# A pair stream in which the second turn stands ahead of the values, and two sums that move to the end of VectorE's step

## The chip, the core and the metric

The kernel runs on one core of a Trainium2 chip. A core has TensorE (matrix products and transposes, called PE in the rows, its weight loads PEld), VectorE (DVE), ScalarE (ACT), GpSimd (POOL) and SyncE (SP), each with an instruction queue of its own that is worked off in order; they meet through semaphores. The metric is the device time of one execution in microseconds; the runs of before are told by their median.

## What is computed

The reference is a stack of four layers over x (4 batches, 256 rows, 128 columns), all in float32. Each layer is an attention and a feed-forward part, both added to x. The change touches the three attentions that this kernel runs as one stream:

```python
x = x + _L0_xattn_ref(_layernorm(x, axis=-1), ctx_1024, ctx_1024, mask, w_q, w_k, w_v, w_o)   # 16 heads of 64
x = x + _L0_ffn_ref(_layernorm(x, axis=-1), wqkv, q_scale, k_scale, wo, ...)                   # local attention + gated MLP, 2 layers, 8 heads
x = x + _L1_xattn_ref(ctx_1024, _layernorm(x, axis=-1), mask, ...)                             # 16 heads, 512 keys
...
# inside local attention, for q and k of every head:
q = l2norm(q) * qs
k = l2norm(k) * ksc
q, k = rotary_xpos(q, k)
attn = jax.nn.softmax(where(mask, -big, q @ k.T * 8), axis=-1)
out = attn @ v
```

For every pair of heads that means: scores, the masked maximum, exponentials and their sums, the division by the sums, a transposition of the probabilities, and their product with the values. In local attention the squared norms of q and k must be summed first (`ssq`), and a reciprocal root of them is multiplied in.

## The kernel before

`attention_layers` puts three classes behind one another in one stream of steps: `FirstCross` (32 pairs of heads), a pause of two steps, `LocalLayers` (8 slots, that is 4 batches times 2 layers, of 4 pairs each), a pause of two steps, `SecondCross` (64 steps: a pair of heads for 128 queries). `PairAttention` holds what all pairs have in common, and a step s does different stages of different pairs, on four engines:

- VectorE masks the scores of pair s and takes the maximum (L287), copies the second turn of pair s-2 from PSUM to SBUF (L262) and inverts sums (L270).
- ScalarE takes the exponentials of pair s (L242), copies the output of pair s-3 out (L251), and copies the first turn of pair s-1 (L262).
- GpSimd multiplies the probabilities with the inverted sums (L307).
- TensorE, in `PairAttention.pe`: `pe_turn(2s-3)` transposes the probabilities of the second head of pair s-2 (L199; called turn A from here on), `pe_turn(2s-2)` those of the first head of pair s-1 (turn B), `pe_values` multiplies pair s-3 with its values (L211), `pe_scores` makes the scores of pair s+1 (L187).

Between these stages `between(s, part)` calls, for part 0, 1 and 2, the pieces of the three classes: projections, and in LocalLayers everything else of the layer. Which piece stands in which step is written out by hand. In LocalLayers `run` goes through a table of (step, part, piece) in its order, and a piece is due for slot i when s - step = 4 i. So the four steps of a slot differ, and I call a run through them a round; round i is the one in which slot i is projected, i = 0 overlaps the end of FirstCross.

The pieces of LocalLayers that the text needs: on TensorE `project_qk` (L591), `project_v` (L600), `turn_qk` (L612), `hidden` (L651), `project_mlp` (L659); on ScalarE `copy_v` (L708); on VectorE `sum_squares` for two tiles (L792), `norms_in`, which writes `veps` (L796) from the sums, and `multiply` (L845), the gated product that `project_mlp` waits for; on GpSimd `add_sin` (L756). In FirstCross: the output projection (L415) and the value projection (L405). In SecondCross: the key, value and query projections (L960, L979, L968) and the output projection (L992).

A turn waits for GpSimd's multiplies of its unit (`normed`) and for the copy that empties its PSUM bank: ScalarE's for turn B, VectorE's for turn A. Values wait for both copies of their pair and for the output copy of the pair before. ScalarE's copy of a turn waits for the turn, and stands behind the output copy in ScalarE's queue.

Of the kernel before, what the change touches and what calls it, by code (L numbers as in the profile page):

```python
# [140 lines left out]
class PairAttention:  # L141
# [73 lines left out]
    def pe(self, nc, pe, between, first, steps, before_scores, before_values):  # L215
        for s in range(first, steps):
            if self.has((2 * s - 3) // 2):
                self.pe_turn(nc, pe, 2 * s - 3)
            between(s, 0)
            if self.has(s - self.LAG):  # L220
                before_values(s - self.LAG)
                self.pe_values(nc, pe, s - self.LAG)
            between(s, 1)
            if self.has(s - 1):
                self.pe_turn(nc, pe, 2 * s - 2)
            if self.has(s + 1):
                before_scores(s + 1)
                self.pe_scores(nc, pe, s + 1)
            between(s, 2)
# [286 lines left out]
class LocalLayers:  # L516
# [246 lines left out]
    def dve(self, nc, dve, link, before):  # L763
# [26 lines left out]
        def sum_squares(i, t):  # L790
            dve.wait_ge(self.squares_ready, NT * i + t + 1)
            nc.vector.reduce_sum(net.ssq[:, t, :], m["squares"][:, t, :].rearrange("p (h d) -> p h d", d=DH), AX.X).then_inc(self.summed, 1)  # L792
# [16 lines left out]
        def copy_k(i, t):  # L809
            dve.wait_ge(self.qk_turned, 2 * (NT * i + t) + 2)  # L810
            nc.vector.tensor_copy(m["kT"][i % 2][:, :, t * P:(t + 1) * P],
                                  net.ps[:, FRONT + 1, :].rearrange("p (m s) -> p m s", m=self.HP)).then_inc(self.k_copied, 1)
# [44 lines left out]
        def between(s, part):  # L857
            self.run(s, part, ((-5, 2, columns), (7, 0, add_output), (-1, 0, lambda i: copy_k(i, 1)), (7, 2, norm_in), (8, 0, norm_out),
                               (-4, 0, lambda i: times_cos(i, 0)), (-4, 2, lambda i: times_cos(i, 1)),
                               (-3, 0, lambda i: sum_squares(i, 0)), (-3, 0, lambda i: sum_squares(i, 1)), (-3, 0, norms_in),  # L860
                               (9, 2, multiply), (-2, 0, norms_out), (-2, 0, lambda i: norm_k(i, 0)), (10, 0, add_mlp),
                               (-2, 2, lambda i: norm_k(i, 1)), (-2, 2, lambda i: copy_k(i, 0))))
        return between
# [1527 lines left out]
```

## Time and profile before

| what | value |
|---|---|
| median of three runs | 1136.26 us (1134.66 to 1136.46) |
| the profiled execution | 1132.63 us, span 1130.9 us |
| TensorE, VectorE, ScalarE, GpSimd busy | 973.8, 704.2, 603.1, 313.2 us |
| mean granted TensorE clock | 0.95 |

The profile is one execution. "Busy" on TensorE contains time in which an instruction waits in the array behind another, and the ends of matrix products are modelled; starts are recorded. So where TensorE is busy without a gap, the distance between the starts of two groups tells how long the first one really held the engine.

### The profile page before, as it was taken

What the parts mean: (1) busy time and instruction counts of PE and PEld (TensorE: products, weight loads), DVE (VectorE), ACT (ScalarE), POOL (GpSimd) and SP (SyncE); (2) the same over time, 40 slices, a digit from 0 to 9 for tenths busy, and PEclk for the clock granted to TensorE, in tenths of its full rate; (3) what the DMA queues carried; (4) which work ended last, traced back from release to release, by engine and by line L of the source; (5) the groups of instructions that cost most, each with busy time, mean ns of one, the idle gap of its engine ahead of it and who ended that gap; (6) DMA issues with size and microseconds to landing.
All of it is one profiled execution on the core that took longest, in us unless ns stands there. A gap on an engine that the chain in (4) does not pass through costs nothing. (4 is left out here: it accounts for less than half of the span.)

```text
span 1130.9 us, 20371 instructions
## 1 busy us (share of the span) xinstructions
PE 973.8 (86%) x6680; PEld 700.2 (62%) x6680; DVE 704.2 (62%) x2653; ACT 603.1 (53%) x1612; POOL 313.2 (28%) x454
## 2 busy tenths in 40 slices
PE   4999997678788879999999999979999865694698
PEld 2777774445555556677777777756777644383368
DVE  3565556667777686666656655546656597886641
ACT  2877775556766567566666665543333214462322
POOL 0434335455554442222222233320000110000080
PEclk9999998989999899999999999998999997887799
DMA  8200000000000000000004200000000130000000
GB/s 282 98 2 1 2 1 1 19 1 2 1 1 1 1 2 1 1 2 1 1 1 161 81 2 2 1 2 1 1 1 1 39 128 1 1 1 22 0 1 20
DMA packets 15040, 25.16 MB, mean 22 GB/s; under 512 B 2220, under 2 KB 12503, under 8 KB 14168
## 3 DMA queue, kind: packets, MB, share of 16 engines
q1 hardware_dynamic: 14936, 23.86, 5.9%
q8 instruction: 55, 0.90, 0.4%
q14 instruction: 49, 0.40, 0.1%
HBM read 23.33 MB, written 0.52 MB: 21 GB/s over the span
## 5 line engine op out<-in xcount | busy, mean ns | idle before, releaser
L307 POOL TENSOR_SCALAR arena<-arena,recip 128x256 f32<-128x256 f32 (+3 forms) x384 | 199.2, 532 | 440.9 <-DVE recip L270 440.8
L242 ACT ACTIVATE arena<-arena,negmax 128x256 f32<-128x256 f32 (+3 forms) x384 | 208.5, 544 | 94.4 <-DVE negmax L287 93.9
L199 PE MATMUL ps<-ident,arena 128*128 128x128 f32 x960 | 155.8, 283 | 20.4 <-DVE arena L262 19.1
L199 PEld LDWEIGHTS ps<-ident,arena 128*128 128x128 f32 x960 | 109.5, 143 | 79.3 <-issue 68.5
L287 DVE CUSTOM_DVE_ANT_0 arena<-ps,kmask_all 128x512 f32<-128x512 f32 x128 | 88.0, 691 | 100.2 <-PE ps L187 98.6
L187 PE MATMUL ps<-arena 64*128 64x256 f32 (+2 forms) x768 | 98.8, 376 | 6.6 <-DVE negmax L287 6.5
L211 PE MATMUL ps<-arena 128*64 128x128 f32 (+1 forms) x1280 | 99.9, 295 | 0.0
L262 ACT COPY arena<-ps 128x512 f32<-128x512 f32 (+1 forms) x128 | 71.5, 559 | 49.1 <-PE ps L199 46.3
L211 PEld LDWEIGHTS ps<-arena 128*64 128x64 f32 x1280 | 71.0, 138 | 41.0 <-issue 32.1
L287 DVE CUSTOM_DVE_ANT_0 arena<-ps,mask 128x256 f32<-128x256 f32 x128 | 48.9, 422 | 69.1 <-PE ps L187 45.7
L262 DVE COPY arena<-ps 128x512 f32<-128x512 f32 (+1 forms) x128 | 83.5, 652 | 2.8 <-PE ps L199 2.7
L1359 ACT ACTIVATE arena<-ps 128x512 f32<-128x512 f32 x72 | 42.9, 597 | 71.1 <-PE ps L1325 71.1
L187 PEld LDWEIGHTS ps<-arena 64*128 64x128 f32 x768 | 60.8, 186 | 26.5 <-issue 15.7
L1335 PEld LDWEIGHTS ps<-experts,arena 128*128 128x128 f32 x576 | 67.0, 192 | 8.1 <-issue 8.1
L242 ACT ACTIVATION_READ_ACCUMULATOR arena<-arena,negmax 128x1 f32 x384 | 72.0, 187 | 0.0
L1325 PE MATMUL ps<-arena,experts 128*128 128x512 f32 x144 | 67.2, 612 | 0.0
L1335 PE MATMUL ps<-experts,arena 128*128 128x128 f32 x576 | 67.1, 275 | 0.0
L1382 DVE SCALAR_TENSOR_TENSOR arena<-ps,arena 128x512 f32<-128x512 f32 x72 | 49.0, 690 | 21.4 <-ACT arena L1359 20.1
L2019 POOL TENSOR_SCALAR arena<-arena,cols 128x1024 f32<-128x1024 f32 x8 | 25.2, 3167 | 108.5 <-ACT arena L2001 108.5
L749 POOL TENSOR_TENSOR experts<-arena,sin_t 128x512 f32<-128x512 f32 x32 | 40.3, 1282 | 33.0 <-ACT arena L696 33.0
L251 ACT COPY arena<-ps 128x128 f32<-128x128 f32 (+1 forms) x96 | 28.5, 297 | 39.0 <-PE ps L211 38.6
L1509 POOL TENSOR_SCALAR arena<-iota,r_ptr 128x256 f32<-128x256 f32 x8 | 7.4, 940 | 141.9 <-DVE r_ptr L1545 141.9
(328 smaller groups left out, 1828.7 us busy)
## 6 DMA issues: line engine op xcount, KB each, us to landing
experts<-in_fc SPq DMA_DIRECT2D x1, 2304.0 KB, 9.6
experts<-in_proj SPq DMA_DIRECT2D x1, 2304.0 KB, 14.0
experts<-in_inter SPq DMA_DIRECT2D x1, 2048.0 KB, 10.8
experts<-in_output SPq DMA_DIRECT2D x1, 2048.0 KB, 15.2
arena<-in_L_ffn_wqkv SPq DMA_DIRECT2D x2, 768.0 KB
rows<-in_rows SPq DMA_DIRECT2D x1, 1090.0 KB, 6.1
arena<-in_L_xattn_Wkv SPq DMA_DIRECT2D x1, 1024.0 KB, 8.3
arena<-in_L_ffn_w SPq DMA_DIRECT2D x2, 341.0 KB
```

Of the source, the lines that this page charges most:

```text
L187: done = nc.tensor.matmul(self.net.ps[:, self.score_bank + j, kind.cols[i] + a:kind.cols[i] + b], kind.qT(where, j, qt), kind.kT(where, j, ...
L199: last = nc.tensor.transpose(net.ps[:, self.turn_bank + u % 2, dst:dst + P], net.probs[:, u % 4, src:src + P], net.ident[:])
L211: last = nc.tensor.matmul(net.ps[DH * j:DH * (j + 1), self.out_bank, q:q + n], kind.v(where, j, k), net.probsT[:, (2 * s + j) % 4, at:at + ...
L242: nc.scalar.activation(x, x, ACT.Exp, bias=net.negmax[:, u % 4, i:i + 1], scale=-1.0, accum_out=net.sums[:, u % 4, i:i + 1]).then_inc(self ...
L262: copy(net.probsT[:, u % 4, 0:width], net.ps[:, self.turn_bank + u % 2, 0:width]).then_inc(copied, 1)
L287: nc.vector.tensor_tensor_reduce(out=net.probs[:, u % 4, c], in0=net.ps[:, self.score_bank + u % 2, c], in1=kind.mask(where)[:, c], scale= ...
L307: nc.gpsimd.tensor_scalar(x, x, net.recip[:, u % 4, i:i + 1], 1.0, ALU.mult, ALU.mult).then_inc(self.normed, 1)
L749: last = nc.gpsimd.tensor_tensor(y[:, :, :, a:a + 32], x[:, :, :, b:b + 32], sin[:, :, a:a + 32].unsqueeze(2).to_broadcast([P, 2, H8, 32]) ...
L1325: nc.tensor.matmul(net.ps[:, c, :], net.fc[:, e, c * P:(c + 1) * P], zT[:, j * BANK:(j + 1) * BANK], start=True, stop=True).then_inc(fc_re ...
L1335: last = nc.tensor.matmul(net.ps[:, 4 + v % 2, t * P:(t + 1) * P], hid[:, v % 2, c, t * P:(t + 1) * P], net.proj[:, e, c, :], start=c == 0 ...
L1359: nc.scalar.activation(relu[:, i % 4, :], net.ps[:, i % 4, :], ACT.Relu).then_inc(relu_ready, 1)
L1382: nc.vector.scalar_tensor_tensor(hid[:, g % 2, c, :], net.ps[:, c, :], 0.0, relu[:, c, :], ALU.max, ALU.mult).then_inc(hid_ready, 1)
```

## The change

In `PairAttention.pe`, turn B moves from behind part 1 to the place behind part 0, and values move behind part 1, directly in front of the scores. In the table of `LocalLayers.dve`, the second `sum_squares` and `norms_in` move from part 0 to part 2 of the same step. No instruction is added or removed on any engine, and ScalarE, GpSimd and SyncE keep their order.

```diff
             if self.has((2 * s - 3) // 2):
                 self.pe_turn(nc, pe, 2 * s - 3)
             between(s, 0)
+            if self.has(s - 1):
+                self.pe_turn(nc, pe, 2 * s - 2)
+            between(s, 1)
             if self.has(s - self.LAG):
                 before_values(s - self.LAG)
                 self.pe_values(nc, pe, s - self.LAG)
-            between(s, 1)
-            if self.has(s - 1):
-                self.pe_turn(nc, pe, 2 * s - 2)
             if self.has(s + 1):
                 before_scores(s + 1)
                 self.pe_scores(nc, pe, s + 1)
...
-                               (-3, 0, lambda i: sum_squares(i, 0)), (-3, 0, lambda i: sum_squares(i, 1)), (-3, 0, norms_in),
+                               (-3, 0, lambda i: sum_squares(i, 0)), (-3, 2, lambda i: sum_squares(i, 1)), (-3, 2, norms_in),
```

TensorE in one step of FirstCross, before: turn A, output projection, value projection, values, turn B, scores, projections of q and k.

```order
L199 MATMUL ps<-ident,arena 128x128 x4
L415 MATMUL ps<-arena,experts 128x128 x2
L405 MATMUL ps<-arena,ctxT_all 128x128 x2
L211 MATMUL ps<-arena,experts 64x256 x4
L199 MATMUL ps<-ident,arena 128x128 x4
L187 MATMUL ps<-experts 128x256 x4
L393 MATMUL ps<-arena 128x256
```

And the same step after the change:

```order
L199 MATMUL ps<-ident,arena 128x128 x4
L415 MATMUL ps<-arena,experts 128x128 x2
L405 MATMUL ps<-arena,ctxT_all 128x128 x2
L199 MATMUL ps<-ident,arena 128x128 x4
L211 MATMUL ps<-arena,experts 64x256 x4
L187 MATMUL ps<-experts 128x256 x4
L393 MATMUL ps<-arena 128x256
```

Turn B and values have changed places; nothing else has.

TensorE in the step of a later round of LocalLayers that holds `project_mlp` (L659) and `project_v` (L600, in part 1), up to the turn of q and k (L612), before:

```order
L199 MATMUL ps<-ident,arena 128x128 x3
L659 MATMUL ps<-arena 128x128 x6
L211 MATMUL ps<-arena 64x256 x2
L211 MATMUL ps<-arena 64x128 x2
L600 MATMUL ps<-arena 128x512 x2
L199 MATMUL ps<-ident,arena 128x128 x3
L187 MATMUL ps<-arena 128x128 x2
L187 MATMUL ps<-arena 128x192 x2
L612 MATMUL ps<-ident,arena 128x128 x8
```

After:

```order
L199 MATMUL ps<-ident,arena 128x128 x3
L659 MATMUL ps<-arena 128x128 x6
L199 MATMUL ps<-ident,arena 128x128 x3
L600 MATMUL ps<-arena 128x512 x2
L211 MATMUL ps<-arena 64x256 x2
L211 MATMUL ps<-arena 64x128 x2
L187 MATMUL ps<-arena 128x128 x2
L187 MATMUL ps<-arena 128x192 x2
L612 MATMUL ps<-ident,arena 128x128 x8
```

Turn B now stands ahead of `project_v`, and values behind it.

VectorE in the step of a later round that sums the squares, as a piece of the difference (- before, + after):

```order
-L792 TENSOR_REDUCE ssq<-experts 128x16 x2
+L792 TENSOR_REDUCE ssq<-experts 128x16
+L262 COPY arena<-ps 128x384
+L270 RECIPROCAL recip<-sums 128x2
+L792 TENSOR_REDUCE ssq<-experts 128x16
 L796 TENSOR_SCALAR veps<-ssq 128x32
-L262 COPY arena<-ps 128x384
-L270 RECIPROCAL recip<-sums 128x2
 L845 SCALAR_TENSOR_TENSOR arena<-ps,cols,arena 128x256 x2
```

The copy of turn A (L262) and the reciprocal now stand ahead of the second sum and of `veps`; `multiply` stays last.

## Rows read from the trace of the kernel before

**Rows 1.** Busy time by stage: stretch, length, busy us (instructions) per engine, TensorE's clock.

```profile
core 0: us, PE busy (x) PEld busy (x) DVE busy (x) ACT busy (x) POOL busy (x), PEclk, DMA share, GB/s
25.00:186.00 161.00, 158.61 (x1102) 115.02 (x1100) 94.45 (x447) 123.81 (x398) 64.60 (x128) 1.00 0.06 21
186.00:425.00 239.00, 184.06 (x1151) 120.25 (x1152) 166.66 (x583) 148.80 (x426) 117.71 (x161) 0.94 0.01 3
425.00:756.00 331.00, 325.67 (x2779) 241.70 (x2779) 197.93 (x660) 203.20 (x529) 93.46 (x144) 1.00 0.06 22
```

**Rows 2.** Timeline of TensorE, one step of FirstCross: start, length, instruction, idle before.

```profile
154.09 0.61 PE L415 MATMUL ps<-arena,experts 128*128 128x128 f32 x4
154.53 0.61 PE L405 MATMUL ps<-arena,ctxT_all 128*128 128x128 f32 x4
155.07 1.08 PE L211 MATMUL ps<-arena,experts 128*64 128x256 f32 x8
156.09 0.66 PE L199 MATMUL ps<-ident,arena 128*128 128x128 f32 x4
156.68 1.13 PE L187 MATMUL ps<-experts 64*128 64x256 f32 x8
```

**Rows 3.** Timeline of TensorE at the passage to LocalLayers: values with no turn behind.

```profile
206.15 1.08 PE L211 MATMUL ps<-arena,experts 128*64 128x256 f32 x8
```

**Rows 4.** Timeline of weight loads: scores behind values; values behind the key projection.

```profile
207.16 0.52 PEld L187 LDWEIGHTS ps<-arena 64*128 64x128 f32 x8 [0.39 <-issue]
...
524.01 0.85 PEld L211 LDWEIGHTS ps<-arena 128*64 128x64 f32 x16 [0.76 <-issue]
```

**Rows 5.** Timeline of all engines, a step of SecondCross and the turn after it.

```profile
524.62 0.69 POOL L307 TENSOR_SCALAR arena<-arena,recip 128x512 f32<-128x512 f32 x1 [3.50 <-DVE recip L270]
...
525.04 0.66 PE L199 MATMUL ps<-ident,arena 128*128 128x128 f32 x4
...
525.63 1.13 PE L187 MATMUL ps<-arena 64*128 64x256 f32 x8
...
527.53 0.72 ACT L242 ACTIVATE arena<-arena,negmax 128x512 f32<-128x512 f32 x1 [0.38 <-DVE negmax L287]
...
529.96 0.60 PE L199 MATMUL ps<-ident,arena 128*128 128x128 f32 x4
```

**Rows 6.** Timeline of all engines, first round of LocalLayers; last row: round 2.

```profile
186.68 2.37 POOL L756 TENSOR_TENSOR arena<-arena,experts 128x1024 f32<-128x1024 f32 x1
...
189.83 1.09 PE L199 MATMUL ps<-ident,arena 128*128 128x128 f32 x4 [5.92 <-DVE arena L262]
...
193.61 2.79 PE L600 MATMUL ps<-arena 128*128 128x512 f32 x4
...
198.58 1.07 PE L612 MATMUL ps<-ident,arena 128*128 128x128 f32 x8 [1.75 <-ACT arena L708]
...
246.70 0.87 PE L199 MATMUL ps<-ident,arena 128*128 128x128 f32 x3 [4.08 <-DVE arena L262]
```

**Rows 7.** Timeline of all engines, a later round of LocalLayers (i = 4).

```profile
303.79 2.35 DVE L792 TENSOR_REDUCE ssq<-experts 128x16 f32<-128x1024 f32 x2
...
305.60 2.35 POOL L756 TENSOR_TENSOR arena<-arena,experts 128x1024 f32<-128x1024 f32 x1
...
306.17 1.82 DVE L796 TENSOR_SCALAR veps<-ssq 128x32 f32<-128x32 f32 x1
...
308.45 1.24 DVE L845 SCALAR_TENSOR_TENSOR arena<-ps,cols,arena 128x256 f32<-128x256 f32 x3
...
308.60 0.52 PE L199 MATMUL ps<-ident,arena 128*128 128x128 f32 x3 [1.73 <-DVE arena L262]
...
309.75 1.60 PE L659 MATMUL ps<-arena 128*128 128x128 f32 x12 [0.63 <-DVE arena L845]
...
312.08 1.99 PE L600 MATMUL ps<-arena 128*128 128x512 f32 x4
312.20 0.37 ACT L251 COPY arena<-ps 128x256 f32<-128x256 f32 x1 [0.39 <-PE ps L211]
...
316.03 1.06 PE L612 MATMUL ps<-ident,arena 128*128 128x128 f32 x8 [0.89 <-ACT arena L708]
```

## The prediction, made before the changed kernel was run

> **What bounds the kernel now.** I read the views in this order. First the busy time by stage: the pair stream fills 25 to 756 us, and in its first and third part (FirstCross, SecondCross) TensorE is busy 158.6 of 161 us and 325.7 of 331 us at a granted clock of 1.00, with VectorE and ScalarE at 59 to 77%. In the middle part (LocalLayers) TensorE is busy 184 of 239 us at a clock of 0.94 [rows 1]. So in two of the three parts only TensorE's own order counts, and in the third the waits do. What follows 756 us is not touched.
>
> Then TensorE's instructions in one step of FirstCross [rows 2]. "Busy" hides something there, so read the distance from one row's start to the next row's. Projections and turns use the full array (128\*128 in the rows), values use two column halves (128\*64), scores two row halves (64\*128). The output projection, followed by another full-array piece, takes 154.53 - 154.09 = 0.44. The value projection is the same amount of work, but values follow it: 155.07 - 154.53 = 0.54. The second turn has four 128-column transposes, worth the same 0.44, but comes from values and leaves to scores: 156.68 - 156.09 = 0.59. Values take 1.02 up to the turn. So a change of the array's shape costs something each time, and a step has four: full to values, values to the second turn, turn to scores, scores to full.
>
> **The change on TensorE.** Turn B (my name for the second turn of a step) goes ahead of values, so the shapes run full, values, scores, full: three changes instead of four. Nothing is added or removed. Step by step: the value projection is now followed by a full-array turn, 0.54 becomes 0.44. Turn B comes from a full piece and leaves to values, so 0.59 becomes 0.44 + 0.10 = 0.54. Values now leave straight to scores. That neighbourhood exists in the trace of before, at the passage to LocalLayers where no turn is due: values start at 206.15 [rows 3], the scores' weight load at 207.16 [rows 4], 1.01 against the 1.02 up to a turn. So this junction costs what the old one cost, and a step saves 0.10 + 0.05 = 0.15. In SecondCross turn B has the same 0.59 (525.63 - 525.04) [rows 5], and every second step has the query projection in between part 1, now between turn B and values: again four changes become three. By the code, values, turn B and scores stand together in 28 steps of FirstCross and in 60 of SecondCross: 88 x 0.15 = **13.2 us**, all on the path, because TensorE has no idle time to give it back to. Bounds per step: 0.05 if only one end of the turn gets cheaper, 0.20 if the turn loses all its excess and the projection 0.05 too; 88 x these are 4.4 and 17.6.
>
> **What waits at the new places.** Turn B carries two waits, for GpSimd's multiply of its unit and for ScalarE's copy out of the turn bank; queued behind it are now values, and in between part 1 the query projection, `hidden` or `project_v`. In SecondCross the multiply of a unit starts at 524.62 and takes 0.69, while its turn B comes at 529.96 [rows 5]; 1.5 us earlier still leaves 3 us. ScalarE's order is untouched: output copy, then copy of turn B. The first waits for values, so the second now comes after values too, later within the step by at most the output copy (0.37 for 256 columns in [rows 7]). The next step's turn B needs it only behind the scores and turn A. ScalarE idles 0.38 before the exponentials in the tightest step that I read [rows 5], which just covers it. I cost this at nothing; without that cover see the second rival.
>
> **The change on VectorE, LocalLayers.** Every fourth step VectorE reduces two tiles of squares and makes `veps`; only then does it copy turn A out, and the next step's turn A waits for that copy: 5.92 in the first round [rows 6], 1.73 in the later ones [rows 7]. After the change the copy stands behind one reduction (half of 2.35) and is done before the wait would start. The stall does not simply vanish; the next in line is this.
>
> `veps` (L796) takes 1.82, from 306.17 to 307.99, and GpSimd's add runs from 305.60 to 307.95 [rows 7]: the tiny operation stands still until GpSimd lets go. The Trainium skill, page "SBUF — State Buffer", section "Who interferes with whom", says that such a VectorE operation and GpSimd share a port as an exclusive lock, and the loser "fully blocks". By that rule the move cannot bring `veps` forward, and the trace agrees; a `veps` that ran freely would let the multiply start earlier still, by up to 0.7 by my estimate. Going by the rows, `veps` ends at 307.99 in both orders.
>
> Later rounds (i = 3 to 7, five of them): the gated multiply L845 then starts at about 307.98 instead of 308.45, and `project_mlp` 0.47 before 309.75. But the order on TensorE gives it back: turn B and `project_v` now stand ahead of values, ScalarE's output copy (0.37) can no longer run under them, and it stands ahead of the copies of V (L708), for which the next turn of q and k waits (0.89 at 316.03) [rows 7]. So -0.47 + 0.40 - 0.05 = about -0.1 at that turn. In the step after it TensorE feeds VectorE directly, so a saved change of shape (0.15) stays. About 0.25 a round, **1.2 us** for five.
>
> First round (i = 0): GpSimd's multiply for turn A is done when its add starts, so turn A can start at 186.8 instead of 189.83. Turn B then waits for GpSimd: the add ends at 186.68 + 2.37 = 189.05, the two multiplies of 256 columns follow (0.69 for 512 in [rows 5], so some 0.9 for both), and turn B stands at 190.0 and `project_v` right behind it at 190.5, where before it came at 193.61 [rows 6]. Before, from there to the turn of q and k (198.58) it took 4.97: project_v, turn B, ScalarE's copies. After, values (1.02) and the output copy (0.37) stand in place of turn B (0.59): 5.8. At the full clock project_v alone is 0.8 shorter (L600 takes 2.79 here and 1.99 in [rows 7]); if the clock is still at its lower level of 1.2 GHz, values take up to 1.0 more. So the turn comes between 195.5 and 197.3 instead of 198.58: 1.3 to 3.1, I take 2.2. Rounds 1 and 2 have the same pattern with a shorter stall (4.08 at 246.70) [rows 6] and the same block by GpSimd; I take about a third of the first, 0.8 each. LocalLayers together 2.2 + 1.6 + 1.2 = **5.0 us**, bounds 0 (project_v behind a blocked turn B eats it all, colder clock) and 7.5.
>
> **Sum.** 13.2 + 5.0 = 18.2 us off. The profiled execution took 1132.63 us (span 1130.9), 3.63 under the median of the runs, so 1114.4 for an execution like it, a span of 1112.7, and 1136.26 - 18.2 = 1118 for the median.
>
> **Rivals.**
> *The junction is moved, not removed.* If scores, entered from values, take the 0.15 longer that turn B took, the 88 steps gain nothing and LocalLayers' 5.0 remain: 1131. Against it: [rows 3, 4], two different half-array shapes that meet at the usual price; for it: that is one place, with 128-column scores.
> *ScalarE takes over as the bound.* Output copy and turn copy now bunch behind values; if the 0.38 of idle time [rows 5] is used up in the steps that also copy K or Q, exponentials and all that follows slide until turns wait, and I give half of the 13.2: 1125. Against: 3 us between multiply and turn.
> *Slower.* The weight load behind a large matmul is held much longer: values behind a 512-column key projection waited 0.76, scores behind values 0.39 [rows 4]. If the scores' loads were held as long in every step, 0.38 more minus the 0.15: 88 x 0.23 = 20 lost, less 5.0, 1151. It decides from 0.21 us above the present price of the junction (18.2 / 88). The one place seen speaks against it.
> *The change doesn't do it.* Turn B ahead of values simply waits where values used to run, on GpSimd in LocalLayers and on ScalarE's copy elsewhere, so order changes and times don't: 1136. Against: the slack above; in LocalLayers it is partly what I expect of the first three rounds.
>
> **Chances.** Forecast 0.70, moved junction 0.09, ScalarE 0.10, slower 0.05, no effect 0.06. The forecast's own bounds are 1136.26 - 17.6 - 7.5 = 1111 and 1136.26 - 4.4 = 1132, the ends unlikely together; with the rivals at 1125 and 1131 the range that holds eight in ten is 1110 to 1129. Within 0.2% (2.3 us, about what a measurement here can tell from no change) 0.07, faster 0.87, slower 0.06: nearly all cases except the last two end well below 1134.
>
> **What will show it.** In FirstCross the distance from output projection to value projection to turn B should read 0.44, 0.44, then 0.54 to values and 1.01 to scores; the step shrinks by 0.15. If scores' distance to the next full piece grows, the first rival holds. The wait of 5.9 for VectorE's copy should fall to under 3 and a wait on GpSimd's multiply of some 2.4 appear at the following turn; L796 should still end with GpSimd's add. In the later rounds the wait of 1.73 goes and the one for the copies of V (0.89) grows to about 1.4. Wrong would be the forecast if ScalarE's idle time before the exponentials is gone in SecondCross, or if the clock falls to 1.2 GHz in more of the local rounds.

## The result, and the profile after

The changed kernel takes 1121.45 us (median of 6 runs, 1117.48 to 1122.46), the kernel before 1134.89 in the same comparison (6 runs, 1130.2 to 1136.46): a ratio of 0.9885, with a 95% interval of 0.986 to 0.9909. Forecast were 1118 and a range of 1110 to 1129. The profiled execution took 1121.23 us, its span is 1119.5, against 1132.63 and 1130.9 before: 11.4 us less, where the working said 18.2.

The profiles are single executions, and the executions of one kernel differ: of eleven of the kernel before (those that stand beside e1 below) five have a mean granted TensorE clock of 0.950 and take 1130.2 to 1132.8 us, six have 0.938 to 0.941 and take 1134.3 to 1139.5. The profile of before, at 0.950, is like the first five; that of the changed kernel, at 0.930, is like five of its six. So the medians are 13.4 us apart and the profiles 11.4.

The busy time by stage, after, with the columns of [rows 1]:

```profile
core 0: us, PE busy (x) PEld busy (x) DVE busy (x) ACT busy (x) POOL busy (x), PEclk, DMA share, GB/s
25.00:183.00 158.00, 154.16 (x1110) 114.64 (x1106) 96.07 (x450) 124.66 (x399) 66.38 (x130) 1.00 0.06 21
183.00:420.00 237.00, 190.94 (x1158) 126.92 (x1157) 165.14 (x589) 149.70 (x433) 117.92 (x165) 0.88 0.01 3
420.00:745.00 325.00, 312.77 (x2767) 237.72 (x2765) 197.99 (x659) 195.73 (x519) 93.68 (x140) 1.00 0.06 22
745.00:1119.50 374.50, 304.81 (x1628) 224.37 (x1628) 236.12 (x922) 122.00 (x252) 34.94 (x17) 0.87 0.05 16
```

The row of before for the last stretch, which [rows 1] does not have:

```profile
756.00:1130.90 374.90, 297.31 (x1628) 218.51 (x1628) 238.07 (x931) 121.59 (x252) 37.27 (x18) 0.89 0.05 16
```

Three things are to be seen. In the outer stages the clock is 1.00 as before and TensorE has less to do. In LocalLayers the clock is 0.88 (0.94 before), and TensorE is busier than before although it does the same work. And in the last row, which the change doesn't touch, the clock also fell, from 0.89 to 0.87, and TensorE's busy time rose from 297.3 to 304.8.

TensorE in one step of FirstCross, after (start, duration, what), against [rows 2]:

```profile
105.81 0.61 PE L415 MATMUL ps<-arena,experts 128*128 128x128 f32 x4
106.26 0.61 PE L405 MATMUL ps<-arena,ctxT_all 128*128 128x128 f32 x4
106.70 0.60 PE L199 MATMUL ps<-ident,arena 128*128 128x128 f32 x4
107.23 1.08 PE L211 MATMUL ps<-arena,experts 128*64 128x256 f32 x8
108.25 1.13 PE L187 MATMUL ps<-experts 64*128 64x256 f32 x8
109.31 0.70 PE L393 MATMUL ps<-arena 128*128 128x256 f32 x2
```

From start to start: 0.45, 0.44, 0.53, 1.02, and 1.06 from the scores to the next full-array piece. Forecast were 0.44, 0.44, 0.54 and 1.01. A step of FirstCross went from 5.06 to 4.91. A step of SecondCross went from 4.35 to 4.20 with a key projection, and from 4.86 to 4.66 with query and value projections, so 0.15 in the one and 0.20 in the other. Three steps, in which ScalarE also brings the rows of the next batch in (L1032), kept their length (5.39 and 5.38): TensorE's wait for that work grew by what the new order saved. One of the three, before and after:

```profile
537.51 1.13 PE L979 MATMUL ps<-arena,kv_in 128*128 128x128 f32 x8 [0.30 <-ACT kv_in L1032]
```

```profile
528.64 1.13 PE L979 MATMUL ps<-arena,kv_in 128*128 128x128 f32 x8 [0.48 <-ACT kv_in L1032]
```

For the rest of the text four lengths are enough. They run to the first q and k product of LocalLayers (L591), from there to the first key projection of SecondCross (L960, LocalLayers), from there to the last output projection (L992, SecondCross), and from there to the end. All are starts read from TensorE's timeline, in us, in one profiled execution each; the medians come from all runs of a kernel, and that of before differs by comparison.

| kernel | to first L591 | LocalLayers | SecondCross | after it | span | median |
|---|---|---|---|---|---|---|
| before | 174.5 | 257.5 | 322.3 | 376.5 | 1130.9 | 1134.3 to 1136.1 |
| after | 169.8 | 254.7 | 313.6 | 381.4 | 1119.5 | 1121.45 |
| e1 order alone | 170.3 | 260.8 | 313.6 | 379.8 | 1124.5 | 1126.13 |
| e2 sums alone | 173.6 | 249.7 | 322.3 | 381.2 | 1126.9 | 1125.81 |
| e3 old order in LocalLayers | 170.5 | 246.1 | 313.8 | 379.8 | 1110.1 | 1116.14 |
| e4 project_v ahead of turn B | 169.6 | 246.2 | 313.6 | 376.4 | 1105.9 | 1112.52 |
| f1 wait filled | 170.5 | 251.4 | 313.6 | 379.2 | 1114.8 | 1115.99 |
| d2, two more copies | 170.5 | 257.8 | 313.6 | 380.0 | 1121.9 | 1122.37 |
| d4, four | 170.2 | 255.5 | 313.6 | 381.6 | 1120.9 | 1121.76 |
| d8, eight | 170.0 | 254.8 | 313.6 | 380.3 | 1118.8 | 1121.44 |
| e6, e4 and V copied early | 170.6 | 239.3 | 313.6 | 379.9 | 1103.4 | 1103.24 |
| e7, e6 and project_v before turn A | 170.0 | 237.6 | 313.6 | 379.4 | 1100.6 | 1103.70 |

So the change took 4.7 us off before LocalLayers, 2.8 in it, 8.7 in SecondCross, and 4.9 came back behind the pair stream. The start of L591 varies by about half a microsecond from profile to profile, and LocalLayers of one and the same pair stream by up to 3 (after, d2, d4 and d8 read 254.7, 257.8, 255.5 and 254.8). Differences of this size between two rows mean nothing by themselves, so the local readings below go by rounds and by waits. Against their medians the profiled executions of e3 and e4 are 4.3 and 4.8 us short, that of e2 2.9 long.

### The profile page after: what moved, and what is told of

Read it like the earlier page. It is cut to its first block and busy times, and to the rows that moved or that the text cites. A ratio compares the mean times of both kernels' runs of the same rounds, so it can differ in the third digit from the quotient of the medians.

```text
span 1119.5 us, 20371 instructions
## 1 busy us (share of the span) xinstructions
PE 971.1 (87%) x6680; PEld 708.5 (63%) x6680; DVE 702.4 (63%) x2653; ACT 598.0 (53%) x1612; POOL 313.1 (28%) x454
## 5 line engine op out<-in xcount | busy, mean ns | idle before, releaser
L199 PE MATMUL ps<-ident,arena 128*128 128x128 f32 x960 | 152.8, 281 | 13.1 <-POOL arena L307 11.0
L199 PEld LDWEIGHTS ps<-ident,arena 128*128 128x128 f32 x960 | 113.4, 143 | 65.0 <-issue 42.9
L262 DVE COPY arena<-ps 128x512 f32<-128x512 f32 (+1 forms) x128 | 83.4, 651 | 3.1 <-PE ps L199 3.0
L262 ACT COPY arena<-ps 128x512 f32<-128x512 f32 (+1 forms) x128 | 72.1, 563 | 1.1 <-PE ps L199 1.1
```

What stands on the lines that cost most here:

```text
L199: last = nc.tensor.transpose(net.ps[:, self.turn_bank + u % 2, dst:dst + P], net.probs[:, u % 4, src:src + P], net.ident[:])
L262: copy(net.probsT[:, u % 4, 0:width], net.ps[:, self.turn_bank + u % 2, 0:width]).then_inc(copied, 1)
```

## LocalLayers: what took the place of the wait

The first round after the change, all engines (rows of before: [rows 6]):

```profile
181.97 2.36 POOL L756 TENSOR_TENSOR arena<-arena,experts 128x1024 f32<-128x1024 f32 x1
182.07 0.66 PE L199 MATMUL ps<-ident,arena 128*128 128x128 f32 x4 [3.17 <-POOL arena L307]
182.81 1.58 DVE L796 TENSOR_SCALAR veps<-ssq 128x32 f32<-128x32 f32 x1
184.29 1.85 POOL L307 TENSOR_SCALAR arena<-arena,recip 128x256 f32<-128x256 f32 x4
185.29 1.12 PE L199 MATMUL ps<-ident,arena 128*128 128x128 f32 x4 [2.02 <-POOL arena L307]
186.20 3.62 PE L600 MATMUL ps<-arena 128*128 128x512 f32 x4
...
192.87 1.67 PE L612 MATMUL ps<-ident,arena 128*128 128x128 f32 x8 [2.03 <-ACT arena L708]
```

The wait of 5.92 for VectorE's copy is gone. Turn A now waits 3.17 (forecast under 3) and turn B 2.02 (forecast 2.4), both for GpSimd's multiply, which stands behind GpSimd's add (L756). `project_v` (L600) is queued behind turn B and takes 3.62 instead of 2.79. That is the clock, as windows of 4 us in the changed kernel show (columns as above, from TensorE to GpSimd, then the clock):

```profile
184.00:188.00 4.00, 2.71 (x7) 1.68 (x8) 3.38 (x9) 0.46 (x2) 2.15 (x5) 0.50 0.00 0
188.00:192.00 4.00, 2.84 (x11) 0.74 (x9) 0.32 (x1) 1.11 (x3) 0.00 (x0) 0.78 0.00 0
192.00:196.00 4.00, 3.13 (x16) 3.16 (x17) 0.69 (x1) 1.31 (x3) 0.00 (x0) 0.65 0.02 6
```

A granted clock of 0.50 is 1.2 GHz, the lower of the two levels. In narrower stretches the clock is 1.00 until 182.9, 0.50 from 183.0 to 189.7, 1.00 until 193.1, and 0.50 again from 193.2 to 196.5. So it fell when TensorE had waited 3.17 us and just begun to work (turn A, 182.07), before the wait of 2.02 began. `project_v` ran at the lower level, values (189.75) at the full one, and the turn of q and k and what stands behind it at the lower one again.

A round lasts from its first L591 to the next round's. In us:

| round | 0 | 1 | 2 | 3 | 4 | 5 | 6 |
|---|---|---|---|---|---|---|---|
| before | 29.72 | 27.42 | 29.11 | 31.64 | 31.03 | 31.03 | 32.59 |
| after | 30.21 | 27.26 | 30.02 | 30.47 | 30.49 | 30.48 | 30.49 |
| e1 | 31.42 | 27.24 | 30.24 | 32.59 | 30.98 | 30.99 | 30.99 |
| e2 | 25.81 | 27.35 | 27.68 | 32.10 | 31.06 | 31.23 | 30.58 |
| e3 | 25.75 | 26.49 | 26.33 | 31.01 | 31.24 | 30.54 | 30.56 |
| e4 | 24.87 | 27.00 | 27.11 | 30.50 | 30.48 | 30.48 | 30.49 |
| f1 | 28.06 | 26.50 | 29.23 | 30.50 | 30.44 | 32.06 | 30.48 |
| e6 | 23.88 | 25.73 | 26.44 | 29.24 | 29.29 | 29.26 | 29.62 |
| e7 | 25.36 | 26.16 | 24.98 | 29.74 | 29.27 | 29.29 | 29.25 |

The first three rounds of the changed kernel together are 1.2 longer than before (87.49 against 86.25); rounds 3 to 6 are 4.4 shorter, and the last one 0.3 longer. The mean granted clock of the first three went from 0.88 to 0.82. In rounds 3 to 6 it was 0.95, 1.00, 1.00 and 0.95 before, and 0.94 in each of the four after.

## Experiment 1: the two parts of the change apart

e1 is the changed kernel with VectorE's old table:

```diff
-                               (-3, 0, lambda i: sum_squares(i, 0)), (-3, 2, lambda i: sum_squares(i, 1)), (-3, 2, norms_in),
+                               (-3, 0, lambda i: sum_squares(i, 0)), (-3, 0, lambda i: sum_squares(i, 1)), (-3, 0, norms_in),
```

> Only TensorE's new order; VectorE makes both sums and veps at the head of its step, as before. Lengths to compare, before / after: from the first local q and k product (L591) to the first key projection of SecondCross (L960) 257.5 / 254.7 us; from there to the last L992 322.3 / 313.6; what follows 376.5 / 381.4. Theory A (the saved 0.15 us per step is the order's alone; the sums' move mostly moved TensorE's wait in the first rounds from turn A to turn B): the outer stages shorten exactly as in the changed kernel (first L591 4.5 to 4.7 earlier, SecondCross 313.6), turn A waits about 5.5 for VectorE in the first round again, turn B behind it no longer waits, and LocalLayers takes 254 to 256. Rival B (the sums' move carries what LocalLayers gained): LocalLayers takes 257 or more. Total by A 1120 to 1124, by B 1124 to 1127.

e2 is the kernel before with that line the other way round, and the old order on TensorE.

> Only VectorE's move of the second sum and of veps; TensorE's order as before. Both theories: FirstCross and SecondCross as before (first L591 at 174.5, SecondCross 322.3). Theory A (with the old order turn A no longer waits for VectorE, and turn B comes behind values and project_v, when GpSimd's multiply is done): the early rounds gain what the changed kernel could not, first turn of q and k 3 to 5 us earlier than 198.6, LocalLayers 249 to 254 against 257.5; total 1126 to 1132. Rival B (the wait only passes on to the next in line whatever the order): LocalLayers 256 to 258, total 1133 to 1136.

Measured: e1 1126.13 us, ratio to before 0.9925 (0.9899 to 0.995); e2 1125.81, 0.9924 (0.9899 to 0.995). Each part alone is worth some 8 us, and the 16.6 that they add up to are more than the 13.4 of both together.

What the order is worth outside LocalLayers is settled: SecondCross takes 313.6 or 313.8 in all kernels with the new order there and 322.3 in the two with the old one. Inside, theory A of e1 missed and rival B holds: LocalLayers got longer (260.8) with the order alone, and shorter (249.7) with the sums alone. In e1 turn A waits for VectorE as before, and `project_v` behind it and turn B takes 3.36 (2.79 before):

```profile
185.66 1.09 PE L199 MATMUL ps<-ident,arena 128*128 128x128 f32 x4 [6.22 <-DVE arena L262]
```

Theory A of e2 holds, though its total came out just under the 1126 to 1132 that it gave: the first turn of q and k came at 193.78 instead of 198.58, and round 0 took 25.81 instead of 29.72. TensorE's waits between 165 and 430 us show why (who waits, for whom: us in total, times, longest). Before:

```profile
PE ps L199 <- DVE arena L262: 18.3, 9, 5.9
```

After:

```profile
PE ps L199 <- POOL arena L307: 11.0, 7, 3.2
...
PE ps L199 <- DVE arena L262: 0.9, 1, 0.9
```

e2, sums alone:

```profile
PE ps L659 <- DVE arena L845: 7.5, 5, 1.9
...
PE ps L199 <- POOL arena L307: 5.2, 3, 2.9
PE ps L199 <- DVE arena L262: 1.6, 2, 0.9
```

The move of the sums takes the 18 us of waiting for VectorE away in either order. With the old order on TensorE 5.2 of waiting for GpSimd take their place, with the new one 11.0, because turn B asks for GpSimd's multiply before `project_v` and values instead of after.

## Experiment 2: is it the order, or the clock, in the first rounds

e3 keeps the old order in the steps of LocalLayers alone:

```diff
+            kept = 30 <= s < 66
-            if self.has(s - 1):
+            if self.has(s - 1) and not kept:
                 self.pe_turn(nc, pe, 2 * s - 2)
-            between(s, 1)
+            if not kept:
+                between(s, 1)
             if self.has(s - self.LAG):
                 before_values(s - self.LAG)
                 self.pe_values(nc, pe, s - self.LAG)
+            if kept:
+                between(s, 1)
+            if self.has(s - 1) and kept:
+                self.pe_turn(nc, pe, 2 * s - 2)
```

> The changed kernel with the old order of TensorE kept for the steps of LocalLayers (30 to 65) alone. Theory A (project_v behind a blocked turn B ate the local gain): LocalLayers shortens to what the sums' move alone gives, 249 to 254 us against 254.7 of the changed kernel; outer stages as in the changed kernel but for a few steps; total 1113 to 1121. Rival B (the granted clock, not the order, made the early rounds long): LocalLayers 255 to 258, project_v again 3.6 in the first rounds, total 1121 to 1126. In both the part behind the pair stream may take 376 to 382, whichever way its spells of the lower clock fall.

e4 leaves the new order everywhere and moves one entry of TensorE's table, so that `project_v` no longer stands behind turn B:

```diff
-             self.run(s, part, ((7, 0, project_out), ..., (10, 0, project_mlp),
+             self.run(s, part, ((7, 0, project_out), ..., (10, 0, project_mlp), (-2, 0, project_v),
...
-                                (-2, 1, project_v), (-2, 2, lambda i: turn_qk(i, 0)), (-1, 0, lambda i: turn_qk(i, 1))))
+                                (-2, 2, lambda i: turn_qk(i, 0)), (-1, 0, lambda i: turn_qk(i, 1))))
```

> The changed kernel with project_v ahead of turn B (at the head of its step, behind project_mlp). Theory A (project_v behind a blocked turn B): in the first three rounds project_v runs while turn B waits for GpSimd, turn B's waits of 3.17 and 2.02 shrink by project_v's 2 to 3.6, and the turn of q and k comes 1.5 to 3 us earlier in each; LocalLayers 249 to 253 against 254.7, total 1115 to 1119. Rival B (clock): project_v runs earlier but as long, and the gain is lost in the next wait; LocalLayers 254 to 256, total 1120 to 1123.

f1 leaves `project_v` where the change has it, and lets TensorE do the same four products once more, for nothing, ahead of turn B:

```diff
+        def warm(i):
+            if i < 3:
+                pe.wait_ge(self.cos_done, NT * (i + 1))
+                for t in range(NT):
+                    nc.tensor.matmul(net.ps[:, FRONT + t, :], m["hT"][:, i % 2, t * P:(t + 1) * P],
+                                     self.weights(i)["qkv"][:, 2 * BANK:3 * BANK], start=True, stop=True)
...
-             ... (10, 0, project_mlp),
+             ... (10, 0, project_mlp), (-2, 0, warm),
```

> The changed kernel with one more copy of project_v's four products (without a signal, into the same banks) ahead of turn B in the first three local rounds; project_v itself stays behind turn B. The order of what is waited for is that of the changed kernel; only TensorE has something to do while turn B waits for GpSimd. Theory A (clock: TensorE idles 3.17 and 2.02 us there, and the granted clock falls to 0.50 in the stretch that follows): in the first round the clock stays at 1.00, project_v takes 1.9 instead of 3.6, the first turn of q and k comes at 190.5 to 191.3 instead of 192.87, the first product of the next round at 196 to 198 instead of 200.00; LocalLayers 249 to 253 against 254.7; total 1114 to 1119. Rival B (order alone: project_v stands behind turn B and nothing else matters): turn of q and k at 192.8 to 193.5, LocalLayers 254.5 to 256, total 1121 to 1123.

Measured, ratios to before: e3 1116.14 us, 0.9837 (0.9811 to 0.9863); e4 1112.52, 0.9812 (0.9787 to 0.9837); f1 1115.99, 0.9821 (0.9779 to 0.9863). All three are faster than the changed kernel, LocalLayers of e3 and e4 beyond what theory A expected (246 against 249 at best), and so is e4's total (1112.5 against 1115). The intervals of e3 and f1 just touch that of the changed kernel (0.986 to 0.9909). e4 in its first round:

```profile
181.92 0.66 PE L199 MATMUL ps<-ident,arena 128*128 128x128 f32 x4 [3.17 <-POOL arena L307]
...
182.86 1.88 PE L600 MATMUL ps<-arena 128*128 128x512 f32 x4
185.15 0.66 PE L199 MATMUL ps<-ident,arena 128*128 128x128 f32 x4 [0.41 <-POOL arena L307]
...
188.85 1.06 PE L612 MATMUL ps<-ident,arena 128*128 128x128 f32 x8 [2.03 <-ACT arena L708]
```

And the clock of e4 in the windows shown above for the changed kernel:

```profile
184.00:188.00 4.00, 2.41 (x14) 0.90 (x12) 3.38 (x9) 1.59 (x5) 2.00 (x5) 1.00 0.00 0
188.00:192.00 4.00, 3.15 (x26) 2.85 (x28) 0.97 (x3) 1.83 (x4) 0.00 (x0) 1.00 0.01 2
192.00:196.00 4.00, 3.93 (x26) 2.18 (x22) 3.04 (x13) 1.73 (x8) 0.00 (x0) 1.00 0.02 4
```

Turn A's wait of 3.17 is the same to the hundredth (the expectation had it shrink too; it stands ahead of `project_v`, so it couldn't). Turn B's wait went from 2.02 to 0.41, `project_v` from 3.62 to 1.88, the turn of q and k comes 4.0 earlier, and in this profile the clock stays at 1.00 until 204.4, past the end of the round. Round 0 is 5.3 shorter than in the changed kernel, by one entry of a table.

f1 splits these 5.3 us. The extra products (L607 in f1's lines, where the turn of q and k is L619) fill the wait:

```profile
183.76 1.88 PE L607 MATMUL ps<-arena 128*128 128x512 f32 x4
186.05 0.66 PE L199 MATMUL ps<-ident,arena 128*128 128x128 f32 x4 [0.41 <-POOL arena L307]
186.54 1.88 PE L600 MATMUL ps<-arena 128*128 128x512 f32 x4
...
191.47 1.71 PE L619 MATMUL ps<-ident,arena 128*128 128x128 f32 x8 [2.03 <-ACT arena L715]
```

With `project_v` still behind turn B, it takes 1.88 again: its 3.62 was the clock and not its place. Round 0 is 28.06 long against 30.21, so 2.1 of the 5.3 come back by giving TensorE something to do, although it is work for nothing. Of the other 3.2, `project_v` itself, which still stands behind turn B in f1, is 1.88; and the clock falls a little later there (the turn of q and k takes 1.71 instead of 1.06), which e4 doesn't have. So both theories hold a part, and rival B's numbers for f1 (1121 to 1123) are excluded. Theory A's were too good for the end of the round: the turn of q and k came at 191.47 (190.5 to 191.3 expected) and the next round at 198.60 (196 to 198).

One round of one profile says little of the clock, so here is its mean over the first three rounds in all profiles. With the new order and `project_v` behind a blocked turn B it is 0.81 to 0.83 (after, d2, d4, d8, and e1); with the old order in LocalLayers 0.88 to 0.91 (before, e2, e3); with turn B's wait filled 0.89 and 0.90 (e4, e6, f1; e7, which takes `project_v` out of that wait again, has 0.87). So filling the wait keeps the clock up on the whole, in several profiles, but not in every round: e6 (Experiment 4) has the same order up to `project_v` and the same wait at turn A (3.18), and yet its clock fell to 0.50 there:

```profile
183.83 3.58 PE L600 MATMUL ps<-arena 128*128 128x512 f32 x4
```

Even so turn B follows it without a wait at 187.25, 16.65 behind the round's first L591, while in the changed kernel `project_v` only begins 16.41 behind it. The place counts at either level of the clock.

## Experiment 3: what lies behind the pair stream

The 4.9 us that came back lie behind L992, where not one instruction differs. The largest single piece are 32 products of 512 columns (L1648). In before, after, e2 and e4, in this order, one row each:

```profile
970.62 15.41 PE L1648 MATMUL ps<-w2in,arena 128*128 128x512 f32 x32 [0.67 <-ACT arena L1689]
```

```profile
955.82 16.64 PE L1648 MATMUL ps<-w2in,arena 128*128 128x512 f32 x32 [0.68 <-ACT arena L1689]
```

```profile
963.33 16.62 PE L1648 MATMUL ps<-w2in,arena 128*128 128x512 f32 x32 [0.67 <-ACT arena L1689]
```

```profile
945.74 15.40 PE L1648 MATMUL ps<-w2in,arena 128*128 128x512 f32 x32 [0.68 <-ACT arena L1689]
```

The same products take 15.4 or 16.6. The granted clock in stretches of 10 us that begin equally far behind L992 (190 us), of before, after and e4, tells the same:

```profile
944.37:954.37 10.00, 8.43 (x41) 6.70 (x40) 9.67 (x24) 5.20 (x12) 0.00 (x0) 0.74 0.01 2
```

```profile
928.08:938.08 10.00, 8.81 (x32) 7.11 (x33) 9.79 (x24) 5.07 (x11) 0.00 (x0) 0.54 0.01 2
```

```profile
919.48:929.48 10.00, 8.42 (x41) 6.72 (x40) 9.67 (x24) 5.21 (x12) 0.00 (x0) 0.74 0.01 2
```

In before and in e4, whose stream ends 25 us earlier, this part of the kernel runs alike within a few hundredths and takes 376.5 and 376.4. In after and in e2 (sums alone), which end their streams 7.6 us apart, it also runs alike, but as the longer version, 381.4 and 381.2. e3, whose stream ends 0.85 us after e4's, has 379.8. So the length doesn't go with whether the kernel is changed. It goes with where the lower clock falls. Seven of the twelve profiles have the same mean clock behind L992, 0.865 or 0.866, and yet 379.4 to 381.6; but where the clock first falls equally far behind the last L992, the lengths agree: 4.1 us behind it in before and e4 (376.5 and 376.4), 4.6 and 4.5 in after and e2 (381.4 and 381.2), 2.8 and 2.9 in e1 and e3 (379.8 both).

To see it without another change in front, three kernels delay this part: VectorE's last copy of the stream is made two, four or eight times more (0.92, 1.84 and 3.67 us by their timelines; what follows, L1296 in the changed kernel's lines, starts that much later behind L992, so no wait takes the delay up there).

```diff
+            for _ in range(8 if b == B - 1 else 0):
+                link(nc.vector.tensor_copy(self.z(b), net.ps[:, self.OUT, 0:S].rearrange("p (t d) -> p t d", d=D)))
             nc.vector.tensor_copy(self.z(b), net.ps[:, self.OUT, 0:S].rearrange("p (t d) -> p t d", d=D)).then_inc(self.z_copied, 1)
```

> The changed kernel with VectorE's last copy of the pair stream (L1062) made three times instead of once, so all behind the stream starts some 0.9 us later. Rival B (what lies behind the stream has a fixed length, longer by the change for some other reason): total up by 0.9, from the last L992 to the end 382.3. Theory A (its length goes by when spells of TensorE's lower clock fall in it): any length between 377 and 382, not simply 0.9 more.

> As the run with two more copies, with four, some 1.8 us later. Rival B: total up by 1.8, last L992 to the end 383.2. Theory A: between 378 and 384, not in line with the delay; at least one of the three delays comes out at or under the changed kernel's total.

> As the run with two more copies, with eight, some 3.6 us later. Rival B: total up by 3.6 (1125), last L992 to the end 385. Theory A: between 380 and 386, not in line with the delay.

Medians 1122.37, 1121.76 and 1121.44 against 1121.45 without a delay. The delay of 3.67 us costs nothing, where a fixed length asks for 1125. The ratios to before, from two comparisons, would hardly decide it (0.9877, 0.9837 to 0.9918, where a fixed length asks for 0.9917), but the profile does: from L992 to the end it has 380.3, not 385. With the delay taken off, what follows L992 is 379.1, 379.8 and 376.7 long: in the profile with eight copies it is the short version again. L1648 there (L1650 in its lines):

```profile
958.54 15.46 PE L1650 MATMUL ps<-w2in,arena 128*128 128x512 f32 x32 [0.67 <-ACT arena L1691]
```

Theory A holds as far as it goes: the length is not fixed, it goes with where the lower clock falls. That this place is set by when the part starts is not shown. Up to L992 d2, d4 and d8 run the changed kernel's stream, and yet in round 0 the clock falls at 182.9 us in after, at 181.8, 184.3 and 183.3 in the three; and executions of the kernel before, all of one program, differ by a mean clock of 0.950 or 0.941 and some 4 us. With one profile per kernel, a shift by the delay can't be told from a shift between executions. The part is 376 to 382 us long in the profiles, and which of these an execution gets I could not have read from the trace of before, nor can I now for a new kernel.

## Experiment 4: what is next late

The prediction named the wait of the turn of q and k for ScalarE's copies of V (L708) as the one that grows. e6 is e4 with those copies ahead of the output copy. It needs a third buffer for V, since values of the pair two rounds back still read the old one; the room is FirstCross's, which is done by then.

```diff
-                                ..., (-2, 2, copy_v),
+                                ..., (-2, 0, copy_v),
...
-                    lambda at, j, k: m["v"][at[0] % 2][:, k, ...
+                    lambda at, j, k: m["v"][at[0] % 3][:, k, ...
...
-                         v=[cut(halves[f"v{i}"], NT) for i in range(2)], ...
+                         v=[cut(halves[f"v{i}"], NT) for i in range(2)] + [cut(cross["v"], NT)], ...
```

> The kernel with project_v ahead of turn B, and ScalarE's two copies of V (L708) at the head of their step, ahead of the output copy, with a third buffer for V in place of two. Theory A (the turn of q and k waits for the copies of V only because they stand behind the output copy of values): that wait, 1.18 us in a steady round and about 2 in the first three, goes; LocalLayers 236 to 241 against 246.2, total 1102 to 1107. Rival B (another wait is right behind it: VectorE's scaled keys, or the exponentials that ScalarE now does later): LocalLayers 244 to 247, total 1110 to 1114.

e7 adds to e6 that `project_v` of the first three rounds stands even ahead of turn A:

```diff
+                               (-3, 2, lambda i: project_v(i) if i < 3 else None),
```

> As the run with early copies of V, and in the first three local rounds project_v stands even ahead of turn A, at the end of the step before, so that it fills TensorE's wait for GpSimd. Theory A (that wait, 3.17 us, is a hole that project_v can fill): first round shorter by 1 to 2 us more, the first three by 2 to 4, LocalLayers 233 to 239. Rival B (the first rounds go by GpSimd's and VectorE's chain to the scaled keys): no more than 0.5 us a round, LocalLayers as in the run with early copies of V.

Measured: e6 1103.24 us, ratio to before 0.9704 (0.9683 to 0.9725); e7 1103.70, 0.9716 (0.9693 to 0.9738). A later round of e6:

```profile
292.75 1.60 PE L659 MATMUL ps<-arena 128*128 128x128 f32 x12 [1.44 <-DVE arena L845]
...
297.14 0.82 PE L187 MATMUL ps<-arena 64*128 64x128 f32 x8
297.89 1.09 PE L612 MATMUL ps<-ident,arena 128*128 128x128 f32 x8
```

The turn of q and k follows the scores without a wait, a round takes 29.3 instead of 30.5, and theory A of e6 holds. What is late now is `project_mlp`, 1.44 for the gated multiply. For e7 theory A missed, and rival B holds for the three rounds together: they take 76.5 us against 76.05 in e6 (single rounds differ by 1.5 either way), and the medians are the same. In its first round turn A's wait for GpSimd shrinks to 1.28, and turn B, in front of which `project_v` no longer stands, waits 2.13 for the same engine. LocalLayers is 237.6 all the same, within theory A's 233 to 239; that comes from its last round, which the edit doesn't touch. e6 beats the kernel before by 33 us and the changed one by 18.

## Why the prediction was right, and where it was off

The direction, the size and the range came out. Point by point, with the profile's own sum of 11.4 us:

- **The change of array shape, 13.2 us: right, in SecondCross partly by luck.** The period of a step of FirstCross fell by 0.15 (4.2 us over 28 steps), as forecast, and SecondCross by 8.7 where 9.0 were forecast (60 steps). There 26 steps, all with a query projection, gave 0.20, the upper bound; 30 gave 0.15; three gave nothing; and the two ends of the stage lost 0.9 together. The sum hides this. The distances in the new neighbourhoods are the forecast ones within 0.01, values in front of scores among them (1.02; 1.01 at the one place of [rows 3, 4]). The moved junction and the held weight load are thereby excluded. A sentence of the Trainium skill fits (page "TensorEngine Tiling (Array Packing)", section "Key Properties"): a switch of the tiling mode drains TensorE. It gives no price, and no run shows the draining itself; here one switch less is worth 0.15 to 0.20 us.
- **ScalarE's cover: right but for three steps.** The idle time before the exponentials of [rows 5], 0.38, reads 0.20 at the same piece of work after, so there the second rival stayed away by a narrow margin. But that was not the tightest step: in the three with L1032 ScalarE had no idle time before the exponentials already in the kernel before (at 490.3, 537.2 and 611.9 us), and the rival took the saving of these three, about 0.5 us. The step of [rows 5], after:

```profile
518.82 0.72 ACT L242 ACTIVATE arena<-arena,negmax 128x512 f32<-128x512 f32 x1 [0.20 <-DVE negmax L287]
```

- **`veps` and GpSimd: right.** L796 ends with GpSimd's add in the first round (184.39 and 184.33) and in a later one (333.82 and 333.78, below), so the page "SBUF — State Buffer" of the Trainium skill, as the prediction cited it, goes on agreeing.
- **The first three rounds, 3.8 us: wrong, they lost 1.2.** The failed step is the paragraph on the first round. Its order of events came true: less the 4.73 us by which the stage began earlier, turn A was put at 186.8 and came at 186.8, turn B at 190.0 and 190.0, `project_v` at 190.5 and 190.9. But `project_v` then took 3.62. I had weighed values at the lower clock (1.0 more) and `project_v` at the full one (0.8 less); it was the other way round. So the turn of q and k came 0.98 earlier in its round (24.06 to 23.08 behind the first L591), under the lower end of 1.3. And what stands behind it had no term at all: with the lower clock from 193.2 to 196.5 it took 7.13 to the next round, where before it took 5.66. Over the three rounds the mean clock was 0.82 instead of 0.88. The lower bound of the local term had named it ("colder clock"); it should have been the value taken. f1 and e4 price it: 2.1 us of round 0 by filling the wait, 5.3 with the place of `project_v`.
- **The later rounds, 1.2 us: too small, they gave 4.1.** A round at the full clock (4 and 5 of before) took 31.03, the changed kernel's rounds take 30.48: 0.55 and not 0.25. `project_mlp` comes 0.40 earlier in its round (0.47 forecast), but the give-back of 0.40 at the turn of q and k did not happen (from `project_mlp` to it 6.28 in both); the wait there grew, but from 0.89 to 1.18 only. The 0.15 in the step behind it came as forecast. The rest are two longer rounds of before (3 and 6), which the changed kernel doesn't have. The experiments tell the two parts apart if rounds at one clock are compared. At 1.00 the order alone takes 30.98 (e1), the sums alone 30.54 to 30.58 (e2, e3), both together 30.44 to 30.50 (e4, f1): nearly all of the 0.55 is the sums'. At 0.94 or 0.95 rounds with the old order take 31.0 to 32.6 (before, e2, e3), while with both parts such a round takes 30.5 as at 1.00 (after, e4, f1): this is what the order adds here. Why the lower clock costs nothing there is not shown. The later round, after (i = 5):

```profile
331.43 2.35 POOL L756 TENSOR_TENSOR arena<-arena,experts 128x1024 f32<-128x1024 f32 x1
332.53 1.29 DVE L796 TENSOR_SCALAR veps<-ssq 128x32 f32<-128x32 f32 x1
...
335.18 1.50 PE L659 MATMUL ps<-arena 128*128 128x128 f32 x12
...
341.46 1.06 PE L612 MATMUL ps<-ident,arena 128*128 128x128 f32 x8 [1.18 <-ACT arena L708]
```

- **"What follows 756 us is not touched": its code isn't, its time is.** In the profiles this is a miss of 4.9 us, as large as that of the first rounds, that was in no term and in no bound. Experiment 3 shows that the part is 376 to 382 us long by where the lower clock falls in it. How much of the 4.9 is the change's doing stays open: the profile of before is one of its shorter executions, and the medians of all executions lost 2 us less.
- **A sign of being wrong that came true.** "If the clock falls to 1.2 GHz in more of the local rounds": it fell in rounds 4 and 5 too, which were at 1.00 before, and longer in the first three. The forecast's range was wide enough for it; the 1118 lies near the 1121.45 in part because misses of either sign add up. Its distance of 18.2 was counted from a median of 1136.26; beside the changed kernel the kernel before had 1134.89, so 13.4 were measured.
- **A slip.** In the rival *Slower* the difference of the two held loads is 0.76 - 0.39 = 0.37, not 0.38; nothing hangs on it.

Together: 18.2, less 5.0 in the first rounds, plus 2.9 in the later ones, less 4.9 behind the stream, plus 0.2 in the outer stages (0.5 more ahead of LocalLayers, 0.3 less in SecondCross) is 11.4. What stays open: how much of the loss in rounds 0 and 2 of e1 is the clock, what sets the place at which the clock falls, and with it what makes LocalLayers of one and the same stream differ by up to 3 us between profiles.

## What to carry to other kernels

Count the changes of array shape in a step of TensorE, and price each from the distance between starts where the same piece stands between other neighbours; here that price held in every steady step of FirstCross (0.15), and in SecondCross a step gave 0.15 or 0.20, or nothing where ScalarE was already without idle time. When a wait is moved, look at what is queued behind the new one, and put work that needs nothing ahead of it: here one table entry was worth 8.5 us in LocalLayers between the profiles (8.9 between the medians), and with it the mean clock of the first three rounds was 0.89 instead of 0.82. And where a kernel has stages in which the clock falls and rises, allow a few microseconds either way for stages that the change doesn't touch.

## What the runs showed of the hardware

- In the changed kernel TensorE waited 3.17 us and the granted clock fell from 1.00 to 0.50 some 0.9 us after it went back to work; it waited 2.02 us more, and the clock stayed low until 189.7. With products in the second wait the mean clock of the first three rounds was 0.89 and 0.90 instead of 0.81 to 0.83, also when they were products for nothing (f1). Useless work made round 0 2.1 us shorter. The same wait does not always have the same effect: behind 3.17 and 3.18 us `project_v` ran at 1.00 in e4 (1.88 us) and at 0.50 in e6 (3.58 us).
- The part behind the stream has not one length but several, from 376.4 to 381.6 us, and profiles in which the clock falls at the same place of it agree within a few hundredths down to single instructions. A delay of 3.67 us in front of it cost nothing in the median. The Trainium skill, page "TensorE: Matmul & The Clock Gate", section "What's actually happening", says that the clock gate's window runs freely and isn't reset when a kernel starts. By that, executions of one kernel should differ among themselves as kernels do, and they do so in part: the eleven of before divide into five with a mean clock of 0.950 and six with 0.938 to 0.941, and of the six of the changed kernel five have 0.930 or 0.931, while the one at 0.940 is the one of 1117.48 us.
